# The transposes of gathered rows put last in TensorE's list of an expert

## The chip, the cores and the metric

The kernel runs on one core of one Trainium2 chip. The metric is the device time of one execution, in microseconds (us). A core has TensorE (matmul, PE in the profile; its weight loads are PEld), VectorE (DVE), ScalarE (ACT), GpSimd (POOL) and SyncE (SP). SyncE issues plain transfers, GpSimd issues indirect ones (gather and scatter by row numbers); both kinds are moved by the same DMA engines.

## The reference

One block of a network over 8 x 1024 tokens of 256 numbers: layer norm, an attention of the delta-rule kind (a scan over time), then layer norm and a mixture of experts. Only the routed part of the last matters here. Each token picks 8 of 64 experts; an expert takes at most 128 tokens.

```python
xb = x_buf[:E * C].reshape(E, C, -1)             # rows of the tokens of each expert, E = 64, C = 128
g = jnp.einsum('ecd,edf->ecf', xb, w_gate)       # d = 256, f = 192
u = jnp.einsum('ecd,edf->ecf', xb, w_up)
h = jax.nn.silu(g) * u
y = jnp.einsum('ecf,efd->ecd', h, w_down).reshape(E * C, -1)
contrib = y[safe] * (flat_w * valid.astype(flat_w.dtype))[:, None]
routed = jax.ops.segment_sum(contrib, tok, num_segments=T)
```

## The kernel before, in words

The kernel has five stages one behind the other: `front`, `scan`, `attn_out`, `route`, `experts`. The change touches `experts` alone, the last. It begins once `route` has left the rows (256 numbers and 64 weights per token) in `rows_dram`, and the counts by which the tokens of an expert are found. It handles the 64 experts in turn: 8 to a turn of a loop, all unrolled (`R` = 8), with the last eight written out behind the loop. Each engine has a list of its own, written by hand, and all waits are counts of semaphores. Buffers: `tp`, `gu`, `yp`, `vr` in PSUM, two of each; `xT`, `aT` two of each; rows `xg`, weighted rows `yw`, row numbers `tok_cur` and weights of experts 8 of each.

What happens to expert e, with the lines of the kernel before:

- VectorE and TensorE find its token numbers: `pick` (L1713 to L1719), `select` on TensorE (L1643, into `vr`), `token` (L1726 to L1737, into `tok_cur`). This runs five to six experts ahead.
- GpSimd gathers its 128 rows of `rows_dram` into `xg` (`gather_rows`, L1567). The gather of expert e is issued right behind the add of expert e-4.
- TensorE transposes the rows (`transposes`, L1621, two instructions, into `tp`); ScalarE copies that to `xT` (`copy_xT`, L1680).
- TensorE multiplies by the gate and up weights (`gate_up`, L1634, eight matmuls that the profile shows as 16, into `gu`); ScalarE takes the tanh (L1686), VectorE makes the hidden values `aT` (L1744, L1749).
- TensorE multiplies by the down weights (`down`, L1651, into `yp`); ScalarE weights the rows (L1698, into `yw`).
- GpSimd adds the rows to the output in memory (`add`, L1573, an indirect transfer that accumulates). Ahead of the next add it waits until this one has landed (a token can be in two experts), until the next expert's `yw` is there, and until the row numbers of the expert after four more are there.
- When `down` of expert e is done, SyncE issues three loads of 192 KB with the weights of expert e+8 (`load_expert`, L1166 and L1168).

In one expert's turn, TensorE's list before is: `gate_up(e+1)`, `transposes(e+2)`, `down(e)`, `select(e+6)`. The transposes wait for the gather of expert e+2, and what stands behind them in the list waits too. ScalarE's list is: tanh of e+1, `copy_xT(e+2)`, weighting of e. `gate_up` waits for `xT`, `down` for `aT`.

Of the kernel before, what the change touches and what calls it, by code (L numbers as in the profile page):

```python
# [8 lines left out]
ACT = mybir.ActivationFunctionType  # L9
AX = mybir.AxisListType  # L10

B, T, D = 8, 1024, 256
# [1484 lines left out]
def experts(nc, m, rings, w_gate, w_up, w_down, rows_dram, counts_dram, out):  # L1497
# [5 lines left out]
    Z = 3  # L1503
# [3 lines left out]
    with ExitStack() as c:  # L1507
        def sb(name, shape, dt=F32):
            return c.enter_context(nc.sbuf_tensor("ex_" + name, shape, dt))
# [19 lines left out]
        xg, xT = sb("xg", [P, R, ROW]), sb("xT", [P, 2, KC, P])  # L1529
        th, t2, aT, yw = sb("th", [FH, 2, 2, P]), sb("t2", [FH, 2, 2, P]), sb("aT", [FH, 2, 2, P]), sb("yw", [P, R, D])  # L1530
        tp = [c.enter_context(nc.psum_tensor(f"ex_tp{k}", [P, 512], F32)) for k in range(2)]
        gu = [c.enter_context(nc.psum_tensor(f"ex_gu{k}", [P, 4, P], F32)) for k in range(2)]
        yp = [c.enter_context(nc.psum_tensor(f"ex_yp{k}", [P, 512], F32)) for k in range(2)]
# [10 lines left out]
        def ring(it, s, ahead):  # L1544

            return (s + ahead) % R, it + ((s + ahead) // R + 1)

        def has(e):
            return not isinstance(e, int) or e < E

        @block.sync
        def _(sp):
            with sp.Fori(0, ITS - 1) as it:
                for s in range(R):

                    sp.wait_ge(y_ready, it * R + (s + 1 + Z))
                    load_expert(sp, m, it * R + (s + R), s, w_gate, w_up, w_down)
# [54 lines left out]
        @block.tensor  # L1612
        def _(pe):
            def transposes(e, it, s, ahead):
                r, fills = ring(it, s, ahead)
                d = r % 2
                pe.wait_ge(x_in[r], fills * 16)

                pe.wait_ge(xT_ready, e + (-1 + Z))
                for k in range(KC):  # L1620
                    last = pe.transpose(tp[d][:, k * P:(k + 1) * P], xg[:, r, k * P:(k + 1) * P], ident[:])  # L1621
                last.then_inc(tp_ready, 1)

            def gate_up(e, it, s, ahead):
                r, fills = ring(it, s, ahead)
                d = r % 2
                pe.wait_ge(w_in[r], fills * 48)
                pe.wait_ge(xT_ready, e + (1 + Z))

                pe.wait_ge(a_ready, e + (-1 + Z))  # L1630
                for g in range(2):
                    for f in range(2):
                        for k in range(KC):
                            last = pe.matmul(gu[d][0:FH, g * 2 + f, :], WGU[:, r, g, k, f * FH:(f + 1) * FH],  # L1634
                                             xT[:, d, k, :], start=k == 0, stop=k == KC - 1)
                last.then_inc(gu_ready, 1)

            def select(e, d):

                pe.wait_ge(picked_ready, e * 4 + (4 + Z))  # L1640

                pe.wait_ge(tok_ready, e + (-1 + Z))
                pe.matmul(vr[d][:, 0:NC], chosen[:, d], picked[:, d], start=True, stop=True).then_inc(sel_ready, 1)  # L1643

            def down(e, it, s):
                d = s % 2
                pe.wait_ge(a_ready, e + (1 + Z))

                pe.wait_ge(yw_ready, e + (-1 + Z))
                for f in range(2):  # L1650
                    last = pe.matmul(yp[d][:, 0:D], aT[:, d, f, :], WD[:, s, f, :], start=f == 0, stop=f == 1)  # L1651
                last.then_inc(y_ready, 1)

            def experts_of(it):
                for s in range(R):
                    e = it * R + s
                    if has(e + 1):
                        gate_up(e + 1, it, s, 1)
                    if has(e + 2):
                        transposes(e + 2, it, s, 2)  # L1660
                    down(e, it, s)
                    if has(e + PA + 1):
                        select(e + PA + 1, s % 2)

            for e in range(PA + 1):
                select(e, e % 2)
            transposes(0, 0, 0, 0)
            gate_up(0, 0, 0, 0)
            transposes(1, 0, 1, 0)
            with pe.Fori(0, ITS - 1) as it:  # L1670
                experts_of(it)
            experts_of(ITS - 1)

        @block.scalar
        def _(act):
            def copy_xT(e, d):
                act.wait_ge(tp_ready, e + (1 + Z))

                act.wait_ge(gu_ready, e + (-1 + Z))
                act.copy(xT[:, d].rearrange("p k t -> p (k t)"), tp[d][:, 0:KC * P]).then_inc(xT_ready, 1)  # L1680

            def tanh(e, d):
                act.wait_ge(gu_ready, e + (1 + Z))

                act.wait_ge(t2_ready, e + (-1 + Z))
                act.activation(th[:, d], gu[d][0:FH, 0:2, :], ACT.Tanh, scale=0.5).then_inc(th_ready, 1)  # L1686

            def experts_of(it):
                for s in range(R):
                    e = it * R + s  # L1690
                    if has(e + 1):
                        tanh(e + 1, (s + 1) % 2)
                    if has(e + 2):
                        copy_xT(e + 2, s % 2)
                    act.wait_ge(y_ready, e + (1 + Z))


                    act.activation(yw[:, s], yp[s % 2][:, 0:D], ACT.Copy, scale=xg[:, s, bass.ds(e + D, 1)]  # L1698
                                   ).then_inc(yw_ready, 1)

            copy_xT(0, 0)
            tanh(0, 0)
            copy_xT(1, 1)
            with act.Fori(0, ITS - 1) as it:
                experts_of(it)
            experts_of(ITS - 1)

        @block.vector
# [91 lines left out]
```

## Time and profile before

| | us |
|---|---|
| median of 3 runs | 2265.64 (2264.15 to 2266.48) |
| the profiled execution | 2264.68 |
| its span, first to last instruction | 2263.0 |
| `experts` (from the first add to the last add) | 1936.3 to 2255.0 |

TensorE is busy for 81% of the span, VectorE 75%, GpSimd 58%, ScalarE 37%; the mean granted clock of TensorE is 0.937 of full speed. These shares are means over five stages of different kinds: most of them come from the scan. The stage of the experts is the last seventh of the time. In a row of the timeline, a wait stands at its end in brackets, with what ended it; for GpSimd the profile often names an engine that had long been done.

### The profile page before, as it was taken

What the parts mean: (1) busy time and instruction counts of PE and PEld (TensorE: products, weight loads), DVE (VectorE), ACT (ScalarE), POOL (GpSimd) and SP (SyncE); (2) the same over time, 40 slices, a digit from 0 to 9 for tenths busy, and PEclk for the clock granted to TensorE, in tenths of its full rate; (3) what the DMA queues carried; (4) which work ended last, traced back from release to release, by engine and by line L of the source; (5) the groups of instructions that cost most, each with busy time, mean ns of one, the idle gap of its engine ahead of it and who ended that gap; (6) DMA issues with size and microseconds to landing.
All of it is one profiled execution on the core that took longest, in us unless ns stands there. A gap on an engine that the chain in (4) does not pass through costs nothing. (4 is left out here: it accounts for less than half of the span.)

```text
span 2263.0 us, 39645 instructions
## 1 busy us (share of the span) xinstructions
PE 1829.9 (81%) x11264; PEld 1443.1 (64%) x11264; DVE 1697.7 (75%) x4155; ACT 848.0 (37%) x2348; POOL 1320.5 (58%) x1025
## 2 busy tenths in 40 slices
PE   6588988988989989889889887765688886777775
PEld 3476776766867767768677676654555553656664
DVE  6699999899988988989989989973544455555452
ACT  2245444445444544544534433225133331222221
POOL 0587877867868768678777787747000000455554
PEclk9699999999999999999999999996889999898888
DMA  8213112213022122120311220007252123677774
GB/s 235 95 24 94 57 38 85 57 40 94 22 74 75 38 67 79 35 76 22 93 57 38 71 61 10 10 10 230 91 144 84 66 79 86 147 176 173 171 172 77
DMA packets 280790, 189.69 MB, mean 84 GB/s; under 512 B 177696, under 2 KB 272032, under 8 KB 278560
## 3 DMA queue, kind: packets, MB, share of 16 engines
q1 hardware_dynamic: 261040, 161.28, 24.6%
q0 software_dynamic: 12288, 18.88, 4.9%
q10 hardware_dynamic: 7280, 7.34, 1.0%
q8 instruction: 85, 1.39, 0.3%
q14 instruction: 97, 0.79, 0.1%
HBM read 116.92 MB, written 70.55 MB: 83 GB/s over the span
## 5 line engine op out<-in xcount | busy, mean ns | idle before, releaser
L650 PE MATMUL sc_S<-sc_outer,ident 128*128 128x128 f32 x4096 | 596.5, 293 | 204.7 <-DVE sc_outer L1010 166.5
L650 PEld LDWEIGHTS sc_S<-sc_outer,ident 128*128 128x128 f32 x4096 | 513.4, 198 | 352.7 <-issue 181.4
L874 POOL TENSOR_TENSOR sc_sqp<-sc_Sc,sc_lanes 128x1024 f32<-128x1024 f32 x256 | 518.4, 2025 | 137.6 <-ACT sc_Sc L559 135.3
L986 DVE TENSOR_REDUCE sc_DU<-sc_prod 128x32 f32<-128x544 f32 x512 | 370.5, 724 | 41.0 <-DVE sc_prod L974 37.2
L974 DVE TENSOR_TENSOR sc_prod<-sc_S,sc_lanes 128x512 f32<-128x512 f32 x512 | 350.9, 685 | 54.8 <-PE sc_S L650 32.8
L1010 DVE TENSOR_TENSOR sc_outer<-sc_DU,sc_lanes 128x512 f32<-128x512 f32 x512 | 352.9, 689 | 17.1
L559 ACT COPY sc_Sc<-sc_S 128x128 f32<-128x128 f32 x512 | 191.5, 386 | 393.0 <-DVE sc_prod L974 392.6
L856 POOL TENSOR_TENSOR sc_uq<-sc_U,sc_KQ 128x256 f32<-128x256 f32 x256 | 197.0, 769 | 162.4 <-ACT sc_U L508 162.4
L657 PE MATMUL sc_OT<-ident,sc_sqp 128*128 128x128 f32 x2048 | 270.0, 276 | 0.0
L657 PEld LDWEIGHTS sc_OT<-ident,sc_sqp 128*128 128x128 f32 x2048 | 238.1, 144 | 0.0
L704 PE MATMUL sc_pj<-pj_W,pj_nT 128*128 128x512 f32 x448 | 237.1, 612 | 0.7 <-ACT sc_pj L529 0.7
L1573 POOL DMA_INDIRECT out_dram<-ex_yw,ex_tok_cur x64 | 101.6, 1588 | 146.1 <-DVE ex_tok_cur L1737 65.3
L508 ACT COPY sc_U<-sc_DU 128x64 f32<-128x64 f32 x256 | 54.3, 212 | 301.9 <-DVE sc_outer L1010 301.0
L1596 POOL MEMSET ex_zero<- 128x1 f32 x1 | 0.1, 98 | 286.2 <-POOLq L57 286.2
L1005 DVE TENSOR_REDUCE sc_DU<-sc_xprod 128x32 f32<-128x128 f32 x512 | 147.8, 289 | 8.8
L1634 PE MATMUL ex_gu<-ex_xT,wgu 128*96 128x128 f32 x1024 | 150.2, 309 | 1.1 <-ACT ex_xT L1680 0.6
L996 DVE TENSOR_TENSOR sc_xprod<-sc_X,sc_DU 128x128 f32<-128x128 f32 x512 | 141.7, 277 | 4.6 <-POOL sc_X L847 4.5
L1634 PEld LDWEIGHTS ex_gu<-ex_xT,wgu 128*96 128x96 f32 x1024 | 136.4, 189 | 6.8 <-issue 1.7
L724 PEld LDWEIGHTS sc_GH<-sc_hprod,ident 128*128 128x128 f32 x512 | 77.3, 190 | 34.0 <-issue 34.0
L797 POOL TENSOR_TENSOR sc_hprod<-sc_lanes 128x1024 f32<-128x1024 f32 (+1 forms) x64 | 98.3, 1550 | 0.0
L1102 PE MATMUL ao_ps<-ao_w_out_sb,ao_oT 128*128 128x256 f32 x256 | 64.2, 412 | 33.0 <-DMA ao_oT<-scan_dram 31.6
L1621 PE MATMUL ex_tp<-ident,ex_xg 128*128 128x128 f32 x128 | 29.1, 312 | 73.6 <-DMA ex_xg<-rows_dram,ex_tok_cur 73.6
(187 smaller groups left out, 2834.7 us busy)
## 6 DMA issues: line engine op xcount, KB each, us to landing
sc_lanes<-lanes_dram SPq DMA_DIRECT2D x16, 2048.0 KB, 8.1
lanes_dram<-sc_stage SPq DMA_DIRECT2D x112, 256.0 KB, 4.1
wgu<-in_L_ffn_w_gate_dram SPq DMA_DIRECT2D x64, 192.0 KB, 3.0
wgu<-in_L_ffn_w_up_dram SPq DMA_DIRECT2D x64, 192.0 KB, 3.6
wd<-in_L_ffn_w_down_dram SPq DMA_DIRECT2D x64, 192.0 KB, 3.7
rows_dram<-rt_rows SPq DMA_DIRECT2D x16, 640.0 KB, 3.3
scan_dram<-sc_ow SPq DMA_DIRECT2D x16, 512.0 KB, 4.2
x_again<-in_L_attn_x_dram SPq DMA_DIRECT2D x8, 1024.0 KB, 12.2
```

The costliest lines, as they stand in the source:

```text
L559: act.copy(Sc[:, i % RS, :, h * HI:(h + 1) * HI].rearrange("p j i -> p i j"), S[h][:, 0:HI * HD].rearrange("p (i j) -> p i j", j=HD)).then ...
L650: last = pe.matmul(S[h][:, 0:HI * HD].rearrange("p (i j) -> p i j", j=HD), m["ident"][:], outer[:, h, :, t, :], start=False, stop=t == MB ...
L657: return pe.matmul(OT[:, 0:P], piece.rearrange("p r t -> p (r t)"), m["ident"][:], start=start, stop=stop, is_transpose=True)
L704: last = pe.matmul(pj[:], nT[:, u, k, 2 * g:2 * g + 2, :].rearrange("p b t -> p (b t)"), by_head(W[:, k], half), start=False, stop=k == 1, ...
L856: pool.tensor_tensor(uq[:, g, :, r].rearrange("p s (t i) -> p s t i", i=HD), U[:, b % R].rearrange("p i (s o) -> p s o i", o=1) .broadcast ...
L874: pool.tensor_tensor(sqp[:, g, :, r].rearrange("p j (t i) -> p j t i", i=HD), Sc[:, b % RS].rearrange("p j (o i) -> p j o i", o=1) .broadc ...
L974: v.tensor_tensor(prod[:, b % 2, half[h], :, 0:HD], S[h][:, 0:HI * HD].rearrange("p (i o j) -> p i o j", o=1, j=HD) .broadcast_to([P, HI, ...
L986: v.tensor_reduce(diff[b % 2][:, h], prod[:, b % 2, half[h]], AX.X, ALU.add, negate=True).then_inc(step[h], 1)
L996: v.tensor_tensor(xprod[:, h], X[:, s, b, half[h], :].rearrange("p i (a b) -> p i a b", b=MB), diff[b % 2][:, h].rearrange("p i (o b) -> p ...
L1005: v.tensor_reduce(Up[b % 2][:, half[h], :], xprod[:, h], AX.X, ALU.add).then_inc(u_ready, 1)
L1010: v.tensor_tensor(outer[:, h], Up[b % 2][:, half[h], :].rearrange("p i (t o) -> p i t o", o=1) .broadcast_to([P, HI, MB, HD]), key, ALU.mu ...
L1634: last = pe.matmul(gu[d][0:FH, g * 2 + f, :], WGU[:, r, g, k, f * FH:(f + 1) * FH], xT[:, d, k, :], start=k == 0, stop=k == KC - 1)
```

## The change

On TensorE `transposes(e+2)` moves behind `down(e)` and `select(e+6)`. On ScalarE the weighting of e moves ahead of `copy_xT(e+2)`. The waits of each piece move along with it and stay the same.

```diff
@@ TensorE
                     if has(e + 1):
                         gate_up(e + 1, it, s, 1)
-                    if has(e + 2):
-                        transposes(e + 2, it, s, 2)
                     down(e, it, s)
                     if has(e + PA + 1):
                         select(e + PA + 1, s % 2)
+                    if has(e + 2):
+                        transposes(e + 2, it, s, 2)
@@ ScalarE
                     if has(e + 1):
                         tanh(e + 1, (s + 1) % 2)
+                    act.wait_ge(y_ready, e + (1 + Z))
+                    act.activation(yw[:, s], yp[s % 2][:, 0:D], ACT.Copy, scale=xg[:, s, bass.ds(e + D, 1)]
+                                   ).then_inc(yw_ready, 1)
                     if has(e + 2):
                         copy_xT(e + 2, s % 2)
-                    act.wait_ge(y_ready, e + (1 + Z))
-
-
-                    act.activation(yw[:, s], yp[s % 2][:, 0:D], ACT.Copy, scale=xg[:, s, bass.ds(e + D, 1)]
-                                   ).then_inc(yw_ready, 1)
```

TensorE's instructions over one expert inside the loop, before (`ex_gu` is gate_up, `ex_tp` the transposes, `ex_yp` down, `ex_vr` selection; ISA and REGISTER_ALU belong to waits):

```order
L1643 MATMUL ex_vr<-ex_picked,ex_chosen 128x131
L1634 MATMUL ex_gu<-ex_xT,wgu 96x128 x8
L1621 MATMUL ex_tp<-ident,ex_xg 128x128 x2
L1651 MATMUL ex_yp<-wd,ex_aT 128x256 x2
L1640 ISA
L1642 REGISTER_ALU
L1643 MATMUL ex_vr<-ex_picked,ex_chosen 128x131
```

The same place in the changed kernel:

```order
L1621 MATMUL ex_tp<-ident,ex_xg 128x128 x2
L1634 MATMUL ex_gu<-ex_xT,wgu 96x128 x8
L1651 MATMUL ex_yp<-wd,ex_aT 128x256 x2
L1640 ISA
L1642 REGISTER_ALU
L1643 MATMUL ex_vr<-ex_picked,ex_chosen 128x131
L1621 MATMUL ex_tp<-ident,ex_xg 128x128 x2
L1634 MATMUL ex_gu<-ex_xT,wgu 96x128 x8
```

Down now follows gate_up directly, and the transposes stand right ahead of the gate_up that uses their result, with ScalarE's copy between the two.

ScalarE's instructions at the same place, before (`ex_th` is the tanh, `ex_xT` the copy, `ex_yw` the weighting):

```order
L1686 ACTIVATE ex_th<-ex_gu 96x256
L1677 REGISTER_ALU
L1680 COPY ex_xT<-ex_tp 128x256
L1698 ISA
L1698 ACTIVATE ex_yw<-ex_yp,ex_xg 128x256
```

And in the changed kernel, where the weighting has line L1694:

```order
L1686 ACTIVATE ex_th<-ex_gu 96x256
L1694 ISA
L1694 ACTIVATE ex_yw<-ex_yp,ex_xg 128x256
L1677 REGISTER_ALU
L1680 COPY ex_xT<-ex_tp 128x256
```

The weighting and the copy have changed places; GpSimd's and SyncE's lists of the stage are the same.

## Rows read from the trace of the kernel before

**Rows 1.** The adds on GpSimd: duration ns min/median/max, first and last start; landing

```profile
L1573 POOL DMA_INDIRECT out_dram<-ex_yw,ex_tok_cur x64: 1552/1587/1688, 1936.3 to 2255.0; - x64
...
DMA to landing us min/median/max: 3.6/3.9/4.9
```

**Rows 2.** Timeline, one undisturbed expert: start us, us, engine, line, work [idle before]

```profile
2002.07 1.59 POOL L1573 DMA_INDIRECT out_dram<-ex_yw,ex_tok_cur  x1 [1.87 <-DMA out_dram<-ex_yw,ex_tok_cur]
...
2002.90 0.44 PE L1621 MATMUL ex_tp<-ident,ex_xg 128*128 128x128 f32 x2 [1.27 <-DMA ex_xg<-rows_dram,ex_tok_cur]
...
2003.18 1.03 PE L1651 MATMUL ex_yp<-wd,ex_aT 96*128 96x256 f32 x4
2003.38 0.37 ACT L1680 COPY ex_xT<-ex_tp 128x256 f32<-128x256 f32 x1 [1.33 <-PE ex_tp L1621]
2003.96 1.06 POOL L1567 DMA_INDIRECT ex_xg<-rows_dram,ex_tok_cur  x1 [0.30 <-issue]
...
2004.14 0.23 PE L1643 MATMUL ex_vr<-ex_picked,ex_chosen 64*128 64x131 bf16 x1
...
2004.35 0.47 ACT L1698 ACTIVATE ex_yw<-ex_yp,ex_xg 128x256 f32<-128x256 f32 x1 [0.60 <-PE ex_yp L1651]
2004.38 0.37 SPq L1166 DMA_DIRECT2D wgu<-in_L_ffn_w_gate_dram  x1
...
2006.94 1.59 POOL L1573 DMA_INDIRECT out_dram<-ex_yw,ex_tok_cur  x1 [1.93 <-DMA out_dram<-ex_yw,ex_tok_cur]
```

**Rows 3.** Waits of the stage: engine, work, waited for: us, times, longest

```profile
PE ex_tp L1621 <- DMA ex_xg<-rows_dram,ex_tok_cur: 73.6, 38, 3.7
```

**Rows 4.** Timeline: add and next weighting, first and last late expert of 14

```profile
1961.62 1.60 POOL L1573 DMA_INDIRECT out_dram<-ex_yw,ex_tok_cur  x1 [1.85 <-DVE ex_tok_cur L1737]
...
1965.64 0.47 ACT L1698 ACTIVATE ex_yw<-ex_yp,ex_xg 128x256 f32<-128x256 f32 x1 [1.00 <-PE ex_yp L1651]
...
2211.52 1.59 POOL L1573 DMA_INDIRECT out_dram<-ex_yw,ex_tok_cur  x1 [1.84 <-DMA out_dram<-ex_yw,ex_tok_cur]
...
2215.14 0.47 ACT L1698 ACTIVATE ex_yw<-ex_yp,ex_xg 128x256 f32<-128x256 f32 x1 [1.16 <-PE ex_yp L1651]
```

**Rows 5.** Gathers' landing: 1937 to 2221 us (loads run), 2221 to 2238 (none)

```profile
DMA to landing us min/median/max: 2.9/3.7/5.2
...
DMA to landing us min/median/max: 2.9/3.1/3.1
```

**Rows 6.** Chain that ended last, at half clock: start us, us, what

```profile
2146.73 1.71 PE ex_yp L1651 x4
...
2148.66 3.66 PE ex_gu L1634 x16
```

**Rows 7.** Timeline, last experts: gate_up and down back to back

```profile
2242.18 1.91 PE L1634 MATMUL ex_gu<-ex_xT,wgu 128*96 128x128 f32 x16
...
2243.93 1.03 PE L1651 MATMUL ex_yp<-wd,ex_aT 96*128 96x256 f32 x4
```

**Rows 8.** Stretches: us, busy PE, PEld, DVE, ACT, POOL; clock, DMA share, GB/s

```profile
1934.00:2221.00 287.00, 220.62 (x1308) 181.06 (x1306) 143.72 (x628) 66.95 (x170) 148.54 (x112) 0.87 0.73 173
...
2003.60:2004.60 1.00, 1.00 (x7) 0.58 (x6) 0.19 (x2) 0.40 (x2) 0.70 (x2) 1.00 0.52 53
...
2006.60:2007.60 1.00, 0.00 (x0) 0.00 (x0) 0.73 (x2) 0.10 (x1) 0.66 (x1) 1.00 0.95 307
```

**Rows 9.** The last eight adds (2221 to 2256 us, no loads): landing

```profile
DMA to landing us min/median/max: 3.7/3.8/3.9
```

**Rows 10.** Chain that ended last, two adds: start us, us to landing

```profile
2109.28 3.93 DMA out_dram<-ex_yw,ex_tok_cur
...
2114.28 4.17 DMA out_dram<-ex_yw,ex_tok_cur
```

**Rows 11.** Timeline, SyncE: first of three loads of weights, around those adds

```profile
2107.85 0.37 SPq L1166 DMA_DIRECT2D wgu<-in_L_ffn_w_gate_dram  x1
...
2115.93 0.37 SPq L1166 DMA_DIRECT2D wgu<-in_L_ffn_w_gate_dram  x1
```

More of the change, by code:

```diff
@@ L1692, in experts_of @@
                         tanh(e + 1, (s + 1) % 2)
-                    if has(e + 2):
-                        copy_xT(e + 2, s % 2)
                     act.wait_ge(y_ready, e + (1 + Z))
@@ L1699, in experts_of @@
                                    ).then_inc(yw_ready, 1)
+                    if has(e + 2):
+                        copy_xT(e + 2, s % 2)
             copy_xT(0, 0)
```

## The prediction

> **What bounds the kernel now.** I read the waits of the last stage first, then the groups of the two indirect transfers of GpSimd, then one undisturbed expert in order of time, then the late ones. The stage handles one expert per turn. Its clock is the chain of scatter-adds on GpSimd: each add has to land before the next is issued. The 64 adds start between 1936.3 and 2255.0 us [rows 1], so 63 steps take 318.7 us, 5.06 each. A step in which nothing else is late is the one from 2002.07 to 2006.94 us [rows 2]: 4.87 us, made of a landing of 3.9 (the median in [rows 1]) and about 1.0 until the next issue. So 63 × (5.06 - 4.87) = 12 us lie above the bare chain, and no edit on TensorE can win more.
>
> TensorE waits 73.6 us for gathered rows, in 38 waits ahead of the transposes [rows 3]. Most of that is harmless; it counts only where it makes the weighted rows (yw) late. I call an expert late if its yw ends after the landing of the add ahead of it, taken as that add's start + 3.9. The first such expert: yw ends at 1965.64 + 0.47 = 1966.11, the add ahead started at 1961.62 and so lands at 1965.52, 0.59 late; the last one: 2215.61 against 2211.52 + 3.9 = 2215.42, 0.19 late [rows 4]. Done so for all 63, 14 are late, by 6.4 us together, the largest by 1.4. The other 5.6 of the 12 us are landings over 3.9 and the turn of the loop every eight experts, which the edit doesn't move by itself.
>
> **The change, part by part.** No instruction is added or removed; on TensorE two transposes per expert go behind down and selection, on ScalarE the weighting goes ahead of the copy.
>
> *The old path to an add.* From the start of add e-2: its gather starts 1.89 later (2002.07 to 2003.96 [rows 2]) and lands after 3.7 in the median, 5.2 at worst [rows 5]. Then down starts 0.28 behind the transposes and takes 1.03, and yw starts 0.14 behind down and takes 0.47 [rows 2]. Sum 1.89 + 3.7 + 0.28 + 1.03 + 0.14 + 0.47 = 7.5. It is due one step and a landing later, 4.87 + 3.9 = 8.8. The margin is 1.3; a gather of 5.2 takes 1.5 of it, and the half clock some 0.9 more (0.7 on down, 1.71 against 1.03, [rows 6], and 0.2 as an estimate on the transposes). That is why a slow gather or a slow clock, both frequent, make an expert late.
>
> *The new path.* Down(e) no longer has the wait for rows of e+2 ahead of it. What it still stands behind is gate_up(e+1), whose rows are those of the gather after add e-3, one step earlier. From the start of add e-3: 1.89 + 3.7, then 0.85 from transposes to the end of the copy (2002.90 to 2003.75 [rows 2]), 0.1 as an estimate for TensorE to pick that up, 2.78 from gate_up's start to down's end when they stand back to back (2242.18 to 2244.96 [rows 7]), 0.14 + 0.47: 9.9. It is due at 2 × 4.87 + 3.9 = 13.6. The margin grows from 1.3 to 3.7. At half clock gate_up and down take 3.66 + 1.71 [rows 6], 2.6 more, and the transposes some 0.3 more, an estimate from their 0.44 at full clock; 0.8 is left. Only half clock and a gather of 5.2 together are late, by 0.7. I take the whole 6.4 as won: **-6.4**. Nothing on this side can lose, as long as TensorE keeps up: its step is 0.85 + 0.1 + 2.78 + 0.23 (selection [rows 2]) = 4.0 of 4.87 us at full clock, about 7.0 at half clock.
>
> *The copy laid bare.* Before, the copy of 0.37 ran under down and selection; now gate_up waits for it, and behind gate_up on TensorE down, selection and the next transposes. Its cost is in the 0.95 above, and the cover is the 3.7 us of margin. On ScalarE the copy is queued behind yw, which ends 0.61 behind down's end; selection and transposes take 0.23 + 0.44 = 0.67 there, so it does not delay the copy, and if it did by a tenth the margin would swallow it: 0.
>
> *Selection earlier.* It feeds the token numbers, which the code needs four experts ahead; being earlier wins nothing, 0.
>
> *The first expert.* Down(0) had two transposes ahead of it, with no wait: 0.28 [rows 2], **-0.3**.
>
> *What moves with down: the weight loads.* Down's end lets SyncE issue the three loads for the expert eight on, 0.17 later (2004.21 to 2004.38 [rows 2]). Before, they are issued 2.56 us ahead of the next add, and their traffic is over by the time that add's own rows move: 307 GB/s in 2006.6 to 2007.6, that is 2.2 to 3.2 us after the issue, but 53 GB/s in 2003.6 to 2004.6, 1.5 to 2.5 after an add's start [rows 8]. This quiet place is luck of the old order. In the new one the issue comes at 1.89 + 3.1 + 0.85 + 0.1 + 2.78 + 0.17 = 8.9 after the start of add e-3 (a gather of 3.1, as in the stretch without loads [rows 5], since loads and gathers now pass each other). That is 2 × 4.87 - 8.9 = 0.85 ahead of add e-1. The loads' thick stretch then falls 1.4 to 2.4 us after an add's start, on the place that was quiet.
>
> The trace has no expert with just that distance, so I bound its price. Below: nothing, since adds without any load beside them still take 3.8 [rows 9], 0.1 less than the median. The nearest row: loads issued at 2107.85, 1.43 ahead of the add of 2109.28, which lands after 3.93; the add of 2114.28, with the next loads issued 1.65 behind its start, takes 4.17 [rows 10, 11]; the worst of all is 4.9 [rows 1]. On the three quarters of the stage at full clock I take +0.05, next to the 3.93 row. The granted clock of 0.87 [rows 8] means about 26% at the lower of the two levels (1.2 of 2.4 GHz); there down is 2.8 later, the loads slide right over the add, and I take +0.2, three quarters of the way to the 4.17 row. 0.74 × 0.05 + 0.26 × 0.2 = 0.09 for each of 55 adds: **+4.9**.
>
> The Trainium skill, "DMA: Bandwidth & Descriptors", section "Queues, rings and completion order", says that one DMA engine takes turns, packet by packet, between the queues that have work for it. By that rule a covered add would get half of the engines; what that would give is the third rival below, and the 4.17 row so far bears out less.
>
> Sum: -6.4 - 0.3 + 4.9 = -1.8 us. The profiled execution took 2264.68 us (span 2263.0), 0.96 under the median of the runs; on the median 2265.64 - 1.8 = **2263.8 us**. I count as no change what lies within 0.2%, 4.5 us, about what a measurement of this kernel can tell.
>
> **Rivals.**
> *The loads do no harm.* The adds stay at 3.9 and only the gain is left: -6.7, 2258.9 us. For it: the 3.93 row, and that a shorter wait for gathers (3.1) may keep the clock up, so that few loads slide. Against: 307 GB/s in the place where 53 were.
> *The loads cost more than the wait did; slower.* Place: the landing of each add; break-even at 6.7 / 55 = 0.12 per add, and 0.2 makes it slower by 4.3. At the 4.17 row's 0.27: 14.9 - 6.7 = +8.2, 2273.8 us. For it: those adds are covered as all would be. Against: the loads also leave the gathers alone, and a longer step moves them ahead again: each 0.1 us of step puts the issue 0.2 further ahead of its add.
> *Packets in turn.* An add spends up to 3.9 - 1.59 = 2.3 us on the engines; with 1.0 us of it beside the loads' thick stretch at half speed it is 0.5 longer: 27.5 - 6.7 = +20.8, 2286.4 us. This is what the rule of the skill named above would do.
> *TensorE's clock falls.* gate_up now stands behind a bare copy, so TensorE idles twice per step. If it spent 60% of the stage at half clock its mean step would be 0.6 × 7.0 + 0.4 × 4.0 = 5.8, 0.7 over today's 5.06: some 40 us, 2305. Against: the idle time of a step is the same in sum, and steadier gathers shorten its longest piece.
> *The edit does nothing*, the wait only changes its place: that needs lateness to survive the larger margin; I count it with my forecast, as its time (2265.6) is near it.
>
> **How the numbers follow.** Forecast (an extra landing of 0.04 to 0.2 per add) 0.47, its own range 2261 to 2270; harmless loads 0.33; costly loads 0.14; packets in turn 0.03; clock 0.03. The low end, 2258.0, is the harmless case with almost an us to spare; the high end, 2269.0, is an extra landing of 0.18, and leaves out the costly cases, 0.2. Faster by over 0.2% (under 2261.1): the harmless case and a rim of mine, 0.34; within: 0.47; slower: 0.19.
>
> **What would show it.** Right: yw late on at most three experts; gathers landing in about 3.1 instead of 3.7; adds landing in about 4.0; SyncE's loads issued about 0.9 ahead of an add; gate_up waiting for the copy in each step; a granted clock in the stage of 0.87 or more. Wrong: adds still at 3.9 (then 2259), or at 4.1 and over (then slower than before), or gathers as slow as now, which would mean that loads and gathers still meet.

## The result, and the profile after

| | kernel before | changed kernel |
|---|---|---|
| median us, lowest to highest, 4 runs each | 2264.89 (2263.36 to 2266.48) | 2280.29 (2273.97 to 2282.01) |
| the profiled execution, its span | 2264.68, 2263.0 | 2279.68, 2277.9 |
| first add to last add | 318.7 | 330.5 |

The changed kernel takes 1.0061 times as long (95% interval 1.0038 to 1.0083). It is 0.6% slower, where 1.8 us less was forecast; the median lies above the predicted range.

The spans differ by 14.9 us. Of these 11.8 lie between the first and the last add; 3.0 lie ahead of the first add, in stages whose code is the same. The first add starts anywhere from 1936.3 to 1947.3 us in the profiled executions of this study, so I compare kernels from first add to last add.

The adds (instruction, duration ns min/median/max, first and last start, and landing), which answers to [rows 1]:

```profile
L1573 POOL DMA_INDIRECT out_dram<-ex_yw,ex_tok_cur x64: 1552/1587/1693, 1939.3 to 2269.9; - x64
...
DMA to landing us min/median/max: 3.7/4.0/5.6
```

Issuing an add costs what it did. Its landing does not: the median is 4.0 instead of 3.9, and the longest 5.6. The median hides most of it. The mean over adds 1 to 55, those that can meet a load, went from 3.883 to 4.229, and 24 of the 64 adds are over 4.2 us where 4 were before.

TensorE's waits from 1937 to 2236 us, while weights are being loaded (waiting work, what it waited for, us, times, longest), which answers to [rows 3]:

```profile
PE ex_tp L1621 <- DMA ex_xg<-rows_dram,ex_tok_cur: 49.4, 38, 1.9
PE ex_gu L1634 <- issue: 24.9, 49, 0.5
PE ex_gu L1634 <- ACT ex_xT L1680: 4.3, 8, 0.5
```

The longest wait for gathered rows is 1.9 us where it was 3.7. The two lines of gate_up are the copy laid bare, some 0.5 us in each step.

The gathers of the same stretch, which answers to [rows 5]:

```profile
L1567 POOL DMA_INDIRECT ex_xg<-rows_dram,ex_tok_cur x56: 1061/1065/1077, 1941.3 to 2233.1; - x56
DMA to landing us min/median/max: 2.9/3.1/4.4
```

They land in 3.1 us in the median, as predicted, but in 3.41 in the mean of this stretch (3.69 before): most gathers no longer meet loads, some still do. Where the loads went stands in the timeline of three adds (start us, us, engine, line, work, idle before), which answers to [rows 2, 4, 11]:

```profile
2043.30 0.37 SPq L1166 DMA_DIRECT2D wgu<-in_L_ffn_w_gate_dram  x1
...
2044.80 1.59 POOL L1573 DMA_INDIRECT out_dram<-ex_yw,ex_tok_cur  x1 [3.02 <-DVE ex_tok_cur L1735]
...
2054.46 0.37 SPq L1166 DMA_DIRECT2D wgu<-in_L_ffn_w_gate_dram  x1
...
2054.97 1.59 POOL L1573 DMA_INDIRECT out_dram<-ex_yw,ex_tok_cur  x1 [2.44 <-DMA out_dram<-ex_yw,ex_tok_cur]
...
2056.80 3.48 PE L1634 MATMUL ex_gu<-ex_xT,wgu 128*96 128x128 f32 x16 [0.54 <-ACT ex_xT L1680]
...
2060.12 1.03 PE L1651 MATMUL ex_yp<-wd,ex_aT 96*128 96x256 f32 x4
...
2060.75 1.59 POOL L1573 DMA_INDIRECT out_dram<-ex_yw,ex_tok_cur  x1 [2.82 <-DMA out_dram<-ex_yw,ex_tok_cur]
...
2061.29 0.47 ACT L1694 ACTIVATE ex_yw<-ex_yp,ex_xg 128x256 f32<-128x256 f32 x1 [0.51 <-PE ex_yp L1651]
2061.33 0.37 SPq L1166 DMA_DIRECT2D wgu<-in_L_ffn_w_gate_dram  x1
```

And the landings of these three adds in the chain that ended last (start us, us, what), which answers to [rows 10]:

```profile
2044.80 3.80 DMA out_dram<-ex_yw,ex_tok_cur
...
2054.97 4.79 DMA out_dram<-ex_yw,ex_tok_cur
...
2060.75 4.98 DMA out_dram<-ex_yw,ex_tok_cur
```

The first add has its loads issued 1.50 us ahead and lands in 3.80. The second has them 0.51 ahead: 4.79. The third has them 0.58 behind its start: 4.98. No add waits for yw any more. The yw behind the third add ends at 2061.76, and that add lands at 2065.73. (The brackets of GpSimd's rows name engines that had long been done.)

What moved the third set of loads shows in the stretches of TensorE around it (length, busy PE, PEld, DVE, ACT, POOL; granted clock, DMA share, GB/s), the first of which answers to the stage's row in [rows 8]:

```profile
1937.00:2236.00 299.00, 220.00 (x1315) 176.64 (x1313) 142.28 (x632) 69.95 (x173) 148.83 (x112) 0.91 0.68 166
...
2050.00:2056.00 6.00, 4.11 (x28) 2.98 (x27) 4.11 (x19) 1.65 (x4) 3.26 (x3) 1.00 0.64 156
2057.00:2059.50 2.50, 2.50 (x13) 2.50 (x14) 0.00 (x0) 0.00 (x0) 0.93 (x1) 0.50 0.85 185
```

Between 2057.0 and 2059.5 the granted clock is 0.50, the lower of the two levels; just before, at 1.00, TensorE was busy for 4.11 of 6.00 us. gate_up took 3.48 us instead of 1.96, down came later, and the loads with it. Over the whole stage the granted clock is 0.91 in this execution, against 0.87 before.

The 55 adds sort by where the nearest loads were issued. 29 have them 0.5 to 1.5 us ahead of their start (1.13 in the mean): they land in 4.03. 18 have them between 0.5 ahead and 1.5 behind: 4.74. The other 8 land in 3.80. In 15 of the 18, TensorE ran at half clock for over 0.5 us in the five us before the add; in none of the 29.

### The profile page after: what moved, and what is told of

Its sections match the earlier page's. It is cut to its first block and busy times, and to the rows that moved or that the text cites. A ratio compares the mean times of both kernels' runs of the same rounds, so it can differ in the third digit from the quotient of the medians.

```text
span 2277.9 us, 39659 instructions
## 1 busy us (share of the span) xinstructions
PE 1830.5 (80%) x11264; PEld 1439.7 (63%) x11264; DVE 1695.2 (74%) x4155; ACT 850.8 (37%) x2348; POOL 1321.2 (58%) x1025
## 5 line engine op out<-in xcount | busy, mean ns | idle before, releaser
L1742 DVE SCALAR_TENSOR_TENSOR ex_t<-ex_th,ex_gu 96x256 f32<-96x256 f32 x64 | 26.7, 417 | 166.0 <-ACT ex_th L1686 166.0
```

## The experiments

Theory: the new order moves SyncE's loads onto the adds, and an add that meets them lands later. Rivals: the new lists cost something by themselves; TensorE's clock; or whatever stands between a landing and the next add. To tell them apart, one table over the profiled executions, one to a row. The time from first to last add is the sum of three parts: the landings of 63 adds, what yw came late after a landing, and the rest, from landing or yw to the next issue.

| kernel | loads issued, from an add's start | landings | late | rest | first to last add | median us | ratio to before |
|---|---|---|---|---|---|---|---|
| before | 1.4 to 4.4 ahead of the next add, 2.3 in the mean | 245.3 | 6.8 | 66.6 | 318.7 | 2264.89 | |
| changed | scattered: 1.1 ahead of 29 adds, 0.5 behind the start of 18 (means) | 264.0 | 0 | 66.5 | 330.5 | 2280.29 | 1.0061 |
| new_order_no_loads | none | 240.8 | 0 | 66.7 | 307.5 | 2260.43 | 0.9968 |
| old_order_no_loads | none | 243.5 | 0 | 66.7 | 310.2 | 2259.38 | 0.9961 |
| only_tensor_list | as changed | 268.1 | 0 | 66.5 | 334.6 | 2283.25 | 1.0071 |
| only_scalar_list | as before | 242.3 | 13.2 | 66.5 | 321.9 | 2264.07 | 0.9996 |
| old_order_loads_ahead | 0.7 ahead | 267.9 | 0 | 72.1 | 340.0 | 2290.33 | 1.0098 |
| loads_behind_gather | 0.5 behind | 305.6 | 0 | 67.4 | 373.0 | 2322.36 | 1.0243 |
| new_order_loads_late | 1.7 ahead | 244.2 | 0 | 67.7 | 311.9 | 2257.55 | 0.9962 |
| old_order_loads_late | 1.7 ahead | 243.4 | 0 | 67.7 | 311.1 | 2259.12 | 0.9968 |
| new_order_loads_between | 1.9 behind | 242.7 | 0 | 67.5 | 310.2 | 2259.71 | 0.9976 |
| old_order_loads_between | 1.9 behind | 244.1 | 11.3 | 68.1 | 323.5 | 2272.40 | 1.0020 |
| changed_again | as changed | 270.9 | 0 | 66.7 | 337.7 | 2283.93 | 1.0077 |

Kernels that were sent together were timed beside the kernel before on the same chip (medians 2264.90 to 2267.81), and the ratios are to those runs.

From before to changed: landings +18.7, lateness -6.8, rest -0.1, together +11.8. So the whole loss of this stretch stands in the landings.

**Without the loads.** In both orders SyncE's loads of later experts go, and TensorE's waits for them with them; the weights of experts 0 to 7 stand in for all.

```diff
@@ SyncE
-            with sp.Fori(0, ITS - 1) as it:
-                for s in range(R):
-                    sp.wait_ge(y_ready, it * R + (s + 1 + Z))
-                    load_expert(sp, m, it * R + (s + R), s, w_gate, w_up, w_down)
+            sp.nop()
@@ TensorE
-    pe.wait_ge(w_in[r], fills * 48)
+    pe.wait_ge(w_in[r], 48)
```

> The changed order with the loads of the stage left out: experts 8 to 63 compute with the weights of experts 0 to 7, so the output is another. Theory A: adds land in 3.8 all through, none late, first to last add 308 to 310 us, the run about 2256. Theory B: 325 us or more, about 2272 or more.

> The order before the change with the loads of the stage left out, as in the run beside it: experts 8 to 63 compute with the weights of experts 0 to 7. Theory A: adds 3.8, gathers 3.0, and so hardly an expert late in the old order either: first to last add 309 to 311 us, within 2 us of the changed order without loads; the change by itself then has almost nothing to win. Theory B: the old order is 15 us ahead of the new one here too.

The adds of the new order (the line is L1569 here):

```profile
L1569 POOL DMA_INDIRECT out_dram<-ex_yw,ex_tok_cur x64: 1552/1587/1684, 1937.1 to 2244.6; - x64
...
DMA to landing us min/median/max: 3.7/3.8/4.6
```

and of the old order:

```profile
L1569 POOL DMA_INDIRECT out_dram<-ex_yw,ex_tok_cur x64: 1552/1587/1630, 1942.9 to 2253.1; - x64
...
DMA to landing us min/median/max: 3.7/3.8/5.0
```

Times 2260.43 and 2259.38; ratios 0.9968 (0.9947 to 0.999) and 0.9961 (0.9943 to 0.9979). With the loads gone the changed kernel is not slower than the old order: the loss needs the loads. The second run says more. In the old order too no expert is late, and gathers land in 3.04 instead of 3.65. So the 6.8 us that the change removed were themselves caused by the loads, which before met the gathers. The 5.0 in the old order is a single add at 2228.21, in a kernel without loads; single adds of this kind are taken up under Open.

**One list alone.** only_tensor_list takes the changed list of TensorE with the old one of ScalarE, only_scalar_list the reverse.

```diff
@@ ScalarE, only_tensor_list against the changed kernel
+                    if has(e + 2):
+                        copy_xT(e + 2, s % 2)
                     act.wait_ge(y_ready, e + (1 + Z))
                     act.activation(yw[:, s], yp[s % 2][:, 0:D], ACT.Copy, scale=xg[:, s, bass.ds(e + D, 1)]
                                    ).then_inc(yw_ready, 1)
-                    if has(e + 2):
-                        copy_xT(e + 2, s % 2)
```

> Half the change: the transposes last in TensorE's list, ScalarE's list as before, so the weighting waits behind the copy. Theory A: down and the loads come as early as in the changed kernel, adds 4.1 to 4.3 in the mean; the weighting stands behind the wait for the gather again, a few experts late by 1 to 3 us in sum; first to last add 328 to 336. Theory B (the copy laid bare costs): the same bare copy, about 330 too; what tells them apart here is the adds' landing.

> The other half: TensorE's list as before, ScalarE weights ahead of the copy. Theory A: down stands where it stood, so loads and adds stay as before, 3.88 in the mean; gate_up comes about 0.9 later per expert, which lets TensorE fall behind at half clock: 6 to 12 us late in sum, first to last add 318 to 325. Theory B: gate_up is held up by the copy more than in the changed kernel, so slower than it, 335 or more.

The adds with only TensorE's list changed:

```profile
L1573 POOL DMA_INDIRECT out_dram<-ex_yw,ex_tok_cur x64: 1552/1587/1693, 1947.3 to 2281.9; - x64
...
DMA to landing us min/median/max: 3.7/4.1/5.2
```

with only ScalarE's:

```profile
L1573 POOL DMA_INDIRECT out_dram<-ex_yw,ex_tok_cur x64: 1552/1587/1677, 1936.9 to 2258.8; - x64
...
DMA to landing us min/median/max: 3.7/3.8/4.4
```

2283.25 (ratio 1.0071, 1.0047 to 1.0094) and 2264.07 (0.9996, 0.9982 to 1.001). The loss comes with TensorE's list alone, which sets when down ends and so when the loads go out. No expert is late with it, where I had expected a few. ScalarE's half does not move the loads and is no change that can be measured, though its profile has more lateness (13.2 us) than the kernel before.

**The dose, with the order held.** Here the loads no longer hang on down. SyncE waits for a semaphore of GpSimd's, and a no-operation of GpSimd raises it: in old_order_loads_ahead it stands ahead of the add, in loads_behind_gather (new order) behind the gather.

```diff
@@ SyncE, both
-                    sp.wait_ge(y_ready, it * R + (s + 1 + Z))
+                    sp.wait_ge(turn, it * R + (s + 1 + Z))
@@ GpSimd, old_order_loads_ahead
+                    pool.nop().then_inc(turn, 1)
                     add(s)
                     if has(e + CB):
                         gather_rows((s + CB) % R)
@@ GpSimd, loads_behind_gather
                     add(s)
                     if has(e + CB):
                         gather_rows((s + CB) % R)
+                    pool.nop().then_inc(turn, 1)
```

> The order before the change, but SyncE issues the loads right ahead of each add, about 0.6 us before its start, which is where the changed kernel's order has put them. Theory A: adds land in 4.2 or more in the mean, first to last add takes 330 us or more and the run 2277 or more, though TensorE's and ScalarE's lists are the old ones. Theory B: nothing on TensorE changes, so 319 us and about 2265, with 14 or so late experts as before.

> The changed order, but SyncE issues the loads of an expert's weights when GpSimd has issued the gather in that expert's turn, about 3.0 us after an add's start, instead of when down is done. Theory A, loads on the adds (the loss comes from loads that now run beside each add's own rows): the traffic of the loads falls some 4 to 6.5 us after an add's start, adds land in 3.8 to 3.9 in the mean (4.19 in the changed kernel), no weighted rows are late, first to last add takes about 311 us (330.5 in the changed kernel, 318.7 before), the run some 7 us less than the kernel before, about 2258. Theory B, TensorE (the copy laid bare between transposes and gate_up, or the clock, costs the time): the order of TensorE is that of the changed kernel, so 328 us or more from first to last add and about 2277.

The adds of old_order_loads_ahead, and a load and its add in its timeline:

```profile
L1573 POOL DMA_INDIRECT out_dram<-ex_yw,ex_tok_cur x64: 1552/1587/1629, 1939.5 to 2279.5; - x64
...
DMA to landing us min/median/max: 3.7/4.3/4.7
```

```profile
2054.77 0.37 SPq L1166 DMA_DIRECT2D wgu<-in_L_ffn_w_gate_dram  x1
...
2055.47 1.59 POOL L1573 DMA_INDIRECT out_dram<-ex_yw,ex_tok_cur  x1 [2.33 <-issue]
```

The same of loads_behind_gather:

```profile
L1573 POOL DMA_INDIRECT out_dram<-ex_yw,ex_tok_cur x64: 1552/1587/1694, 1939.4 to 2312.4; - x64
...
DMA to landing us min/median/max: 3.7/4.9/5.6
```

```profile
2059.89 1.59 POOL L1573 DMA_INDIRECT out_dram<-ex_yw,ex_tok_cur  x1 [3.03 <-issue]
2060.40 0.37 SPq L1166 DMA_DIRECT2D wgu<-in_L_ffn_w_gate_dram  x1
```

2290.33 (1.0098, 1.006 to 1.0137) and 2322.36 (1.0243, 1.0202 to 1.0284). The first is the old order with loads 0.70 ahead: it pays 4.30 an add without any change to TensorE's or ScalarE's list, and 5.5 us more in the rest, where the no-operation stands. The second was meant as the cure, expected near 2258, and missed. The no-operation was to fire behind the gather, some 3 us after the add's start. It fired so that the loads went out 0.51 after the add's start, well ahead of the gather's. So it became the worst place of all that were tried, held fixed: 4.99 in the mean for the adds, 1.16 more than with no loads. Neither kernel lets TensorE's clock place the loads (0.86 and 0.85 granted from 1945 to 2230 us). In both, adds that come behind a stretch of half clock land no later than the others: 4.31 against 4.30 us, and 4.96 against 5.01; in the changed kernel it is 4.69 against 4.04. So the clock is not what makes an add land late; it only moved loads onto adds in the changed kernel.

The packets of the transfers show where an add's extra time goes. One row of an add, 1 KB, takes 0.10 us in the median in new_order_no_loads and in loads_behind_gather alike. But its first row starts 2.86 us after the add's start instead of 2.16, and its last 4.43 instead of 3.38 (means over adds 1 to 55). The rows are not moved more slowly one by one; they start later and are spread further apart.

**The loads late.** The same with a memset of one column in the place of the no-operation, behind the gather, in both orders.

```diff
@@ GpSimd, instead of the no-operation
+                    pool.memset(mark[:, s:s + 1], 0.0).then_inc(turn, 1)
```

> The changed order; SyncE issues the loads behind a tiny memset that GpSimd itself executes after it has written the gather's descriptors, so about 3.1 us after an add's start (1.7 ahead of the next add), instead of when down is done. The run before this one with a semaphore instruction in that place fired at 0.5, since that instruction does not wait for the engine. Theory A, loads on the adds: the loads' thick stretch runs from about 0.6 ahead to 1.6 behind the next add's start, its own rows move after that; adds land in 3.85 to 3.95 in the mean, none late, first to last add 310 to 313 us, the run 5 to 9 us less than the kernel before. Theory B, TensorE: as the changed kernel, 330 us and some 14 us more than before. Theory C, any load taken off the end of down collides wherever it is put: 340 us or more.

> The order before the change with the same place for the loads, 3.1 us after an add's start. Theory A: adds 3.85 to 3.95, gathers partly beside loads, so some experts stay late as before: first to last add 314 to 319 us, up to 4 us less than the kernel before or the same, and a few us behind the changed order with the same loads. Theory B: the old order is 10 us or more ahead of the new one.

The adds of the new order, and a load and the next add:

```profile
L1573 POOL DMA_INDIRECT out_dram<-ex_yw,ex_tok_cur x64: 1564/1592/1682, 1943.0 to 2254.9; - x64
...
DMA to landing us min/median/max: 3.7/3.8/4.8
```

```profile
2050.79 0.37 SPq L1166 DMA_DIRECT2D wgu<-in_L_ffn_w_gate_dram  x1
...
2052.47 1.59 POOL L1573 DMA_INDIRECT out_dram<-ex_yw,ex_tok_cur  x1 [1.84 <-DMA out_dram<-ex_yw,ex_tok_cur]
```

The adds of the old order:

```profile
L1573 POOL DMA_INDIRECT out_dram<-ex_yw,ex_tok_cur x64: 1564/1592/1630, 1939.9 to 2251.0; - x64
...
DMA to landing us min/median/max: 3.7/3.8/4.9
```

2257.55 (0.9962, 0.9943 to 0.998) and 2259.12 (0.9968, 0.9947 to 0.999): both beat the kernel before, and the first has the lowest median of the kernels that do all the work. The loads fall into the gap behind the gather: adds land in 3.86 and 3.84, gathers in 3.06 and 3.07, no expert is late (in the old order I had expected a few), and the memset costs 1.1 us in the rest. The two orders cannot be told apart. What wins is the place of the loads.

**The loads between add and gather.** The memset stands between the two, first in the new order, beside the changed kernel once more; later in the old order.

```diff
                     add(s)
+                    pool.memset(mark[:, s:s + 1], 0.0).then_inc(turn, 1)
                     if has(e + CB):
                         gather_rows((s + CB) % R)
```

> The changed order; the same small memset on GpSimd, but between the add and the gather, so that the loads are issued about 1.8 us after an add's start. This asks where the safe stretch for the loads ends. Theory A, with the price going by how much of the loads' traffic runs while an add moves its own rows (2.2 to 3.5 us after its start): the traffic begins near 2.9, so only the last of the rows are beside it; adds land in 4.0 to 4.3 in the mean, first to last add 320 to 336 us. Theory A2, any issue behind the add's own issue is harmless, since the add's rows are then ahead in line: 3.85 and 311 us. Theory C, issue anywhere between 0 and 2 behind an add's start is as bad as 0.5 behind was: 4.8 or more and 365 us or more.

> The changed kernel itself once more, beside the run above on one chip. Theory A: adds 4.15 to 4.3 in the mean, none late, first to last add 326 to 334 us, the run 8 to 18 us more than the kernel before. If its loss was an accident of one execution: adds under 4.0 and less than 5 us.

> The order before the change with the loads issued between add and gather (1.9 us after an add's start), the pair to the run of the changed order with that place, which had gathers of 4.8 us and no expert late. This asks what the changed order is worth by itself. If the larger margin (3.7 against 1.3 us, by the prediction's sum) is real, the slow gathers now make weighted rows late: a gather of 4.8 instead of 3.7 takes 1.1 of the 1.3, and every stretch at half clock the rest, so 15 to 40 experts late by 6 to 25 us in sum, first to last add 316 to 335, against 310.2 with the changed order. If the margin is of no use, none late and 310 us here too.

The adds in the new order, and an add and its load:

```profile
L1573 POOL DMA_INDIRECT out_dram<-ex_yw,ex_tok_cur x64: 1565/1587/1686, 1940.1 to 2250.3; - x64
...
DMA to landing us min/median/max: 3.7/3.9/4.0
```

```profile
2049.20 1.59 POOL L1573 DMA_INDIRECT out_dram<-ex_yw,ex_tok_cur  x1 [1.96 <-DMA out_dram<-ex_yw,ex_tok_cur]
...
2051.07 0.37 SPq L1166 DMA_DIRECT2D wgu<-in_L_ffn_w_gate_dram  x1
```

The adds of the changed kernel, profiled again:

```profile
L1573 POOL DMA_INDIRECT out_dram<-ex_yw,ex_tok_cur x64: 1552/1587/1695, 1938.6 to 2276.3; - x64
...
DMA to landing us min/median/max: 3.7/4.1/5.4
```

The adds of the old order with the loads between:

```profile
L1573 POOL DMA_INDIRECT out_dram<-ex_yw,ex_tok_cur x64: 1564/1587/1687, 1942.1 to 2265.6; - x64
...
DMA to landing us min/median/max: 3.7/3.9/4.6
```

2259.71 (0.9976, 0.9961 to 0.9991), 2283.93 (1.0077, 1.0046 to 1.0108) and 2272.40 (1.002, 1.0003 to 1.0038). I had expected 4.0 to 4.3 of an add whose loads go out 1.87 behind its start; it lands in 3.86. By then the add is past harm, and it is the gather, issued at the same moment, that pays: 4.81 and 4.77 instead of 3.04. In the new order these slow gathers cost nothing, in the old one 11.3 us of lateness: 323.5 against 310.2. So the margin that the change buys is real, worth 11.3 of these 13.3 us here. It pays only where gathers are slow.

The changed kernel, profiled again, loses more than I had expected: its adds land in 4.37 in the mean, and first to last add takes 19.0 us more than before. In this execution TensorE ran at half clock ahead of 26 of the 55 adds instead of 16 (granted 0.87 from 1937 to 2236 us), and 24 adds instead of 18 had loads between 0.5 ahead and 1.5 behind, 21 of them behind half clock. Its gathers land as slowly as those of the kernel before:

```profile
L1567 POOL DMA_INDIRECT ex_xg<-rows_dram,ex_tok_cur x55: 1057/1062/1089, 1940.6 to 2234.9; - x55
...
DMA to landing us min/median/max: 3.0/3.7/5.4
```

## Why the prediction was wrong, by its own steps

**The step that failed: "+4.9" for the loads.** It was 55 × 0.09. Measured is 55 × (4.229 - 3.883) = 19.0. The other terms together say -6.7, and the late experts alone gave back 6.8. With 19.0 in the place of 4.9 the sum would have been +12.3; 11.8 was measured from first to last add. (The second profile of the changed kernel gives 55 × (4.370 - 3.883) = 26.8 for the same term.)

Both halves of the 0.09 were too small. For a plain step I took +0.05; the 29 adds with loads 0.5 to 1.5 ahead pay 4.03 - 3.883 = 0.15, 4.2 us of the 19. For a step with half clock I took +0.2 on 26% of the adds; 18 adds, 33%, pay 4.74 - 3.883 = 0.86, 15.5 us; the other 8 give back 0.7. The share was near, the price four times too low. I had bounded it by the row of 4.17, the nearest to a meeting of loads and add, as if that were the worst. Its loads were issued 1.65 behind the add's start (those of the expert ahead 1.51 ahead of it), and the runs show what that place is: 1.87 behind costs nothing, 0.5 behind costs 1.16. The 4.17 row was the edge of the harm, not its top. Nor was it the nearest: in the kernel before, the add of 2098.33 has loads 1.34 behind its start and takes 4.35, already 0.47 over the mean.

```profile
2098.33 1.59 POOL L1573 DMA_INDIRECT out_dram<-ex_yw,ex_tok_cur  x1 [2.30 <-DVE ex_tok_cur L1737]
...
2099.67 0.37 SPq L1166 DMA_DIRECT2D wgu<-in_L_ffn_w_gate_dram  x1
```

The view that had the answer was [rows 8], 53 against 307 GB/s, which said that loads and adds would meet in full. Such a meeting has no row before, so its price has to be bounded by a working, as the rival of packets in turn tried.

**The rivals.** "The loads cost more than the wait did" is what happened. Its mechanism and its break-even of 0.12 per add hold, its price of 0.27 was still under the 0.35 measured, and 0.14 was too small a chance. "Packets in turn" had the same mechanism with +0.5 per add, 2286.4; 2280.29 lies between the two. I had put it at 0.03 because the 4.17 row seemed to speak against it. The Trainium skill, "DMA: Bandwidth & Descriptors", section "Queues, rings and completion order", says that an engine takes turns packet by packet between its queues. The direction of the runs agrees, 4.99 against 3.83 us for an add in the middle of loads. The size is not that of the rival's working, which made 0.5 of it; 1.16 was measured, and what the rest is was not tested. "The loads do no harm" forecast 2258.9; the kernels in which they do none, by their place, took 2257.55 to 2259.71. "TensorE's clock falls" did not come: 0.91 and 0.87 in the two profiles of the changed kernel against 0.87 before, though two waits per step were there as that rival said. "The edit does nothing" is out: lateness went from 6.8 to none.

**What held.** The margin: least -1.3 before and 1.4 after, median 0.9 and 4.5, where the working had 1.3 and 3.7 for a usual step. The issue of the loads 0.85 ahead of an add in a plain step: 1.13 in the mean of those 29, which were picked as the ones at 0.5 to 1.5. That half clock slides them over the add. The copy laid bare: hidden, and 0.95 us in the median from the transposes' start to gate_up's, just the 0.85 + 0.1 of the working. Gathers at 3.1 held in half: 3.1 in the median of the first profile, 3.7 in the second, where loads that slide behind an add's start still meet the gather (3.94 in the mean with loads 0.5 behind). The -0.3 for the first expert can't be seen beside the spread of the first add.

**What was not seen as one.** The price of the late experts and that of the loads had one cause. Before, the loads met the gathers and made yw late; the change moved them onto the adds, where no margin can absorb them. That is why the old order with late loads wins as much as the new one.

**Open.** Why the first add starts up to 11 us apart from one execution to another was not settled. Single adds stand out (the one at 1965.38 has loads 1.0 ahead and takes 4.92), and loads are not the only cause: in the two kernels without loads four adds take over 4.2 us. During each of the four a packet of 16 KB moves on a queue that the profile names "instruction". The DMA queues and landings of new_order_no_loads from 1961.3 to 1965.8 us, around the one there:

```profile
q8 instruction: 1, 0.02, 1.8%
...
out_dram<-ex_yw,ex_tok_cur POOLq DMA_INDIRECT x1, 4.6
```

The packet starts 2.1 us after that add's start; in the add at 1965.38 one starts 2.3 after it. Two more such packets in those two kernels meet adds of 3.84 and 3.76, starting 0.4 and 3.2 after their start. No run takes these packets away, so that they are the cause is not shown.

## What to carry to other kernels

Where a serial chain of transfers sets the pace, ask of any reordering where it puts the other transfers: one that a margin absorbs (a gather issued steps ahead) can be slowed for nothing, one on the chain pays in full. Tie prefetches to the chain's own engine, behind the transfer that they must not meet, rather than to the end of a computation that slides with TensorE's clock. And a row in which two transfers only touch is no upper bound for what they cost when they meet.

## What the runs showed of the hardware

An accumulating indirect transfer of 128 rows of 256 numbers lands in 3.83 us with no loads, 3.86 or 3.84 with three loads of 192 KB issued 1.7 ahead of it, 4.30 at 0.7 ahead, 4.99 at 0.5 behind, and 3.86 again at 1.87 behind. The scattered adds of the changed kernel fill the gaps: 3.81 with loads over 1.4 ahead, 3.96 at 1.4 to 1.1 ahead, 4.33 at 0.85 to 1.1 behind; the add of the kernel before with loads 1.34 behind took 4.35. So the stretch of issue time that hurts begins near 1.4 ahead and ends between 1.34 and 1.87 behind. The indirect gather, 3.04 alone, takes 4.8 beside the same loads.

A no-operation of GpSimd that stands in its list behind an add and a gather let SyncE issue 0.51 us after the add's start, ahead of the gather's start at 1.9; a memset in the same place, 3.2 us after it. Of the two only the memset, which has a row of its own on GpSimd, marked the end of the issue. The memset of one column took 0.12 us behind the gather; between the add and the gather its row is 0.64 long, of which 0.52 lies under the add's own row.
